# Hypergraph convolution with two norms on 8 cores: start of TensorE, spread of the biases, small steps of the norms and issue of the loads rearranged

### What does this kernel compute?

```python
def hypergraph_conv(x, adj, W, b):
    N, C, _ = adj.shape
    H = (adj != 0).astype(x.dtype)
    w = adj.reshape(N, -1)[:, :C]
    xw = jnp.einsum('ncd,hd->nch', x, W)
    Dn = jnp.einsum('nce,ne->nc', H, w)
    Dn = jnp.where(Dn > 0, 1.0 / Dn, 0.0)
    Be = H.sum(axis=1)
    Be = jnp.where(Be > 0, 1.0 / Be, 0.0)
    m = Be[:, :, None] * jnp.einsum('nce,nch->neh', H, xw)
    out = Dn[:, :, None] * jnp.einsum('nce,neh->nch', H, m)
    return out + b
...
h = jax.nn.relu(hypergraph_conv(x, adj, W1, b1))
h = layer_norm(h, gamma, beta)
y = hypergraph_conv(h, adj, W2, b2)
...
x = _layernorm(x + (y + x), axis=-1)
```

### What does the change do?

TensorE starts with 9 filler pairs (5 before), and the product that spreads b1 stands behind S of graph 0, in place of one filler pair. Both biases are spread with 128 rows: VectorE clears the tile, the load fills its first row. The load of the biases moves from SyncE to ScalarE. SyncE waits for an earlier load before it issues most later ones. GpSimd takes over the addition of epsilon to the variances and the shift of the outer norm (in two steps) from VectorE. The lists of all four engines are reordered.

```diff
-    WARM_UPS = 5
+    WARM_UPS = 9
...
             sp.dma_start(adj_in[:, 0, 0], adj_t[0, :, 0]).then_inc(first_adj_loaded[0], 16)
-            sp.dma_start(b_row[:], b1_b2.partition_broadcast(1)).then_inc(b_loaded, 16)
             load_x(0)
             load_adj(1)
+
+            sp.wait_ge(first_adj_loaded[0], 16)
             load_w1(0)
+            sp.wait_ge(x_loaded[0], 16)
             load_w1(1)
             load_x(1)
+            sp.wait_ge(adj_loaded[1], 16)
             load_adj(2)
+            sp.wait_ge(w1_loaded[0], 16)
             load_x(2)
+            sp.wait_ge(w1_loaded[1], 16)
             load_adj(3)
+            sp.wait_ge(x_loaded[1], 16)
             load_x(3)
+            sp.wait_ge(adj_loaded[2], 16)
             sp.dma_start(w2_in[:], w2).then_inc(w2_loaded, 16)
+            sp.wait_ge(x_loaded[2], 16)
             sp.dma_start(gamma_all[:], gamma.partition_broadcast(P)).then_inc(gamma_loaded, 16)
+            sp.wait_ge(adj_loaded[3], 16)
             sp.dma_start(beta_all[:], beta.partition_broadcast(P)).then_inc(beta_loaded, 16)
...
             def hidden_rstd(n):
+                for b in range(B):
+                    pool.wait_ge(mvh_made[b], n + 1)
+                pool.tensor_scalar(var_h[:, n], mv_h[:, n, :, 1], EPS, None, ALU.add).then_inc(varh_made, 1)
                 pool.wait_ge(varh_made, n + 1)
                 pool.tensor_tensor(rstd_h[:, n], var_h[:, n], minus_half[:], ALU.pow).then_inc(rstdh_made, 1)
...
+            def out_shift(n):
+                pool.tensor_scalar(minus_mean_o[:, n], mv_o[:, n, :, 0], -1.0, None, ALU.mult).then_inc(minus_mean_made, 1)
+                pool.wait_ge(minus_mean_made, n + 1)
+                pool.wait_ge(rstdo_made, n + 1)
+                pool.tensor_tensor(shift_o[:, n], minus_mean_o[:, n], rstd_o[:, n], ALU.mult).then_inc(shift_made, 1)
+
             def last_out_rstd(b):
+                pool.wait_ge(mvo_made, tile(N - 1, b))
+                pool.tensor_scalar(var_o[:, N - 1, b:b + 1], mv_o[:, N - 1, b, 1:2], EPS * HALF * HALF, None,
+                                   ALU.add).then_inc(last_varo_made, 1)
...
             act.dma_start(adj_in[:, 0, 1], adj_t[0, :, 1]).then_inc(first_adj_loaded[1], 16)
+            act.wait_ge(rows_cleared, 1)
+            act.dma_start(b_rows[0:1], b1_b2.partition_broadcast(1)).then_inc(b_loaded, 16)
...
             cut_w1(0)
             cut_w1(1)
+            cut_x(1)
             cut_a(0)
+            keep_b1()
             cut_s(1)
-            cut_x(1)
...
+            dve.memset(b_rows[:], 0.0).then_inc(rows_cleared, 1)
             make_h(0, 0)
             make_h(0, 1)
             invert_counts(0)
-            cut_factor_hi(0)
             scale_edges_hi(0, 0)
             scale_edges_hi(0, 1)
+            cut_factor_hi(0)
...
-                pe.matmul(z_ps[:, 1], ones[0:1, :], b_row[:, 0:DH], start=True, stop=True).then_inc(b1_spread, 1)
+                pe.matmul(z_ps[:, 1], ones[:], b_rows[:, 0:DH], start=True, stop=True).then_inc(b1_spread, 1)
...
             stay_warm(WARM_UPS)
-            spread_b1()
             both_ways_hi(0, 0)
             both_ways_hi(0, 1)
             both_ways_lo(0, 0)
             both_ways_lo(0, 1)
-            stay_warm(1)
+            spread_b1()
             gather_x_hi(0, 0)
             stay_warm(2)
             gather_x_lo(0, 0)
             both_ways_hi(1, 0)
             gather_x_hi(0, 1)
+            both_ways_lo(1, 0)
+            gather_x_lo(0, 1)
             both_ways_hi(1, 1)
-            gather_x_lo(0, 1)
-            both_ways_lo(1, 0)
+            spread_b2()
             both_ways_lo(1, 1)
-            spread_b2()
```

More of the change, by code:

```diff
@@ L50, in hypergraph_kernel @@
         g_lo = sb("g_lo", [P, HB, D], f32r)
-        b_row = sb("b_row", [1, DH + D])
+        b_rows = sb("b_rows", [P, DH + D])
         b1_all = sb("b1_all", [P, DH])
@@ L97, in hypergraph_kernel @@
         rstd_o = sb("rstd_o", [P, N, B])
+        minus_mean_o = sb("minus_mean_o", [P, N, B])
         shift_o = sb("shift_o", [P, N, B])
@@ L118, in hypergraph_kernel @@
         w2_loaded = sem("w2_loaded")
+        rows_cleared = sem("rows_cleared")
         b_loaded = sem("b_loaded")
@@ L182, in hypergraph_kernel @@
         rstdo_made = sem("rstdo_made")
+        minus_mean_made = sem("minus_mean_made")
         shift_made = sem("shift_made")
@@ L273, in out_rstd @@
             def out_rstd(n):
+                pool.wait_ge(mvo_made, B * (n + 1))
+                pool.tensor_scalar(var_o[:, n], mv_o[:, n, :, 1], EPS * HALF * HALF, None, ALU.add).then_inc(varo_made, 1)
                 pool.wait_ge(varo_made, n + 1)
                 pool.tensor_tensor(rstd_o[:, n], var_o[:, n], minus_half[:], ALU.pow).then_inc(rstdo_made, 1)
+            def out_shift(n):
[3 more added lines that the diff above has]
+                pool.tensor_tensor(shift_o[:, n], minus_mean_o[:, n], rstd_o[:, n], ALU.mult).then_inc(shift_made, 1)
             def last_out_rstd(b):
+                pool.wait_ge(mvo_made, tile(N - 1, b))
+                pool.tensor_scalar(var_o[:, N - 1, b:b + 1], mv_o[:, N - 1, b, 1:2], EPS * HALF * HALF, None,
+                                   ALU.add).then_inc(last_varo_made, 1)
                 pool.wait_ge(last_varo_made, b + 1)
@@ L298, in _ @@
             cut_row0(3)
+            widen_beta(0)
             cut_x(3)
-            widen_beta(0)
+            widen_beta(1)
             make_skip(0)
-            widen_beta(1)
             hidden_rstd(0)
+            make_skip(1)
             cut_y(0, 0)
-            make_skip(1)
+            cut_y(0, 1)
             hidden_rstd(1)
-            cut_y(0, 1)
+            make_skip(2)
+            make_skip(3)
             cut_y(1, 0)
-            make_skip(2)
             cut_y(1, 1)
@@ L312, in _ @@
             out_rstd(0)
-            make_skip(3)
+            out_shift(0)
             hidden_rstd(3)
@@ L317, in _ @@
             cut_y(3, 0)
+            out_rstd(1)
             cut_y(3, 1)
-            out_rstd(1)
+            out_shift(1)
             out_rstd(2)
+            out_shift(2)
             last_out_rstd(0)
@@ L423, in _ @@
             cut_s(0, 0)
+            cut_row0(1)
             cut_s(0, 1)
-            cut_row0(1)
-            keep_b1()
             scale_edges_hi(1, 0)
@@ L430, in _ @@
             cut_w1(1)
+            cut_x(1)
             cut_a(0)
+            keep_b1()
             cut_s(1)
-            cut_x(1)
             cut_row0(2)
             halve_b2()
+            cut_row0(3)
             scale_edges_hi(2, 0)
             scale_edges_hi(2, 1)
-            cut_row0(3)
             cut_x(2)
@@ L441, in _ @@
             scale_edges_hi(3, 0)
+            relu(0, 0)
+            cut_s(2)
+            scale_edges_hi(3, 1)
             cut_x(3)
-            cut_s(2)
-            cut_t(0, 0)
-            scale_edges_hi(3, 1)
+            relu(0, 1)
+            hidden_mean(0)
             centre_gain(0)
             centre_gain(1)
+            cut_a(2)
+            cut_t(0, 0)
             cut_g(0)
             cut_g(1)
-            cut_a(2)
+            cut_s(3)
             cut_t(0, 1)
-            cut_s(3)
-            relu(0, 0)
-            relu(0, 1)
             relu(1, 0)
-            hidden_mean(0)
             cut_t(1, 0)
@@ L459, in _ @@
             relu(1, 1)
-            hidden_mean(1)
-            hidden_squares(1)
+            cut_a(3)
             cut_y(0, 0)
@@ L464, in _ @@
             cut_y(0, 1)
-            cut_a(3)
+            hidden_mean(1)
+            hidden_squares(1)
             relu(2, 0)
@@ L469, in _ @@
             relu(2, 1)
+            cut_y(1, 1)
+            hidden_mean(2)
+            relu(3, 0)
             cut_t(2, 1)
-            hidden_mean(2)
-            cut_y(1, 1)
             hidden_squares(2)
-            relu(3, 0)
             cut_t(3, 0)
@@ L477, in _ @@
             hidden_mean(3)
-            cut_t(3, 1)
             hidden_squares(3)
             cut_y(2, 0)
+            normalise_out(0, 0)
             cut_y(2, 1)
-            normalise_out(0, 0)
+            cut_t(3, 1)
             cut_y(3, 0)
+            normalise_out(0, 1)
             cut_y(3, 1)
-            normalise_out(0, 1)
             normalise_out(1, 0)
@@ L568, in hidden_moments @@
                 dve.bn_aggr(mv_h[:, n, 0], bn_h[:, n]).then_inc(mvh_made[0], 1)
[L570 to L573, removed]
             def cut_t(n, b):
@@ L606, in out_moments @@
                 dve.bn_aggr(mv_o[:, n, b], bn_o[:, n, b]).then_inc(mvo_made, 1)
[L608 to L620, removed]
             def normalise_last_out(b):
@@ L666, in _ @@
             make_h(1, 1)
+            invert_counts(1)
             clamp_degrees(0)
-            invert_counts(1)
-            invert_degrees(0)
             cut_factor_hi(1)
             cut_s(0, 0)
+            invert_degrees(0)
             cut_s(0, 1)
+            node_scale(0)
             cut_factor_lo(1)
-            node_scale(0)
```

(150 more changed lines are left out.)

### What does the profiler show before the change?

One profiled execution on the slowest core, in us unless ns is written; L12 is line 12 of the kernel. 1 busy time (PEld: TensorE's weight loads), 2 busy tenths in 40 slices (PEclk: granted clock), 3 DMA queues, 4 the chain that ended last, 5 costly groups with the idle time before them and its releaser, 6 DMA issues.

```text
span 60.3 us, 1112 instructions; the slowest of 8 cores (59.7 to 60.3 us)
## 1 busy us (share of the span) xinstructions
PE 52.6 (87%) x334; PEld 46.8 (78%) x334; DVE 46.0 (76%) x142; ACT 34.3 (57%) x79; POOL 26.3 (44%) x42
## 2 busy tenths in 40 slices
PE   3989999999999998999999999999999999971000
PEld 3942979968899876999899998998999999960000
DVE  0069496029996999999987999939989799799610
ACT  2624099166546938799992644308965945414800
POOL 4110011955454630009540796004924999384700
PEclk9999999999999999999999999999999999999655
DMA  0669999997400000000000000000000000022184
GB/s 0 147 122 228 188 332 362 345 323 268 122 0 0 5 0 0 11 5 0 0 0 0 0 0 0 11 0 0 0 0 0 0 0 0 11 82 92 69 299 154
DMA packets 2743, 4.79 MB, mean 79 GB/s; under 512 B 305, under 2 KB 817, under 8 KB 2738
## 3 DMA queue, kind: packets, MB, share of 16 engines
q1 hardware_dynamic: 2594, 4.59, 25.9%
q10 hardware_dynamic: 144, 0.13, 0.6%
HBM read 3.67 MB, written 1.05 MB: 78 GB/s over the span
## 4 chain that ended last, share of the span: by engine, by line
PE 64%; DVE 11%; POOL 8%; DMA 4%; ACT 3%; issue 3%; POOLq 1%; SPq 1%; DVEq 0%
PE z_ps L791 15%; PE y_ps L791 12%; PE a_ps L791 11%; PE s_ps L791 9%; POOL y_lo L270 5%; DMA b_row<-b_b 4%; DVE gain L631 4%; PE t_ps L885 4%; PE o_ps L791 3%; PE z_ps L801 3%; PE s_ps L885 1%; PE o_ps L797 1%; POOLq L29 1%; POOL rstd_h L266 1%; DVE t_lo L577 1%
## 5 line engine op out<-in xcount | busy, mean ns | idle before, releaser
L270 POOL TENSOR_TENSOR y_lo<-y_all,y_hi 128x256 fp32r<-128x256 f32 x8 | 5.8, 740 | 7.7 <-ACT y_hi L403 7.7
L403 ACT ACTIVATE y_hi<-y_all 128x256 fp32r<-128x256 f32 x8 | 3.3, 414 | 5.9 <-DVE y_all L588 5.9
L495 DVE TENSOR_SCALAR_CACHE_REDUCE HT<-adj_in 128x256 fp32r<-128x256 f32 x8 | 3.0, 414 | 4.3 <-DMA adj_in<-adj_t 4.3
L559 DVE SCALAR_TENSOR_TENSOR pre<-z_ps,dn,b_all 128x512 f32<-128x512 f32 x8 | 5.9, 743 | 0.2 <-PE z_ps L791 0.2
L242 POOL TENSOR_TENSOR x_lo<-x_in,x_hi 128x512 fp32r<-128x512 f32 x3 | 4.1, 1369 | 4.4 <-ACT x_hi L347 4.4
L547 DVE TENSOR_TENSOR a_lo<-a_ps,a_hi 128x512 fp32r<-128x512 f32 x4 | 2.7, 683 | 3.5 <-ACT a_hi L370 3.5
L256 POOL TENSOR_TENSOR skip<-x_in,b_all 128x512 f32<-128x512 f32 x4 | 5.2, 1299 | 0.0
L791 PE MATMUL z_ps<-w1t_hi,a_hi 128*128 128x512 f32 x16 | 5.0, 406 | 0.0
L797 PE MATMUL o_ps<-ones 128*128 128x128 f32 x16 | 4.2, 430 | 1.0 <-POOL ones L282 1.0
L791 PE MATMUL z_ps<-w1t_hi,a_lo 128*128 128x512 f32 x16 | 5.0, 406 | 0.0
L791 PE MATMUL z_ps<-w1t_lo,a_hi 128*128 128x512 f32 x16 | 5.0, 395 | 0.0
(11 more groups left out here) (120 smaller groups left out, 159.5 us busy)
## 6 DMA issues: line engine op xcount, KB each, us to landing
x_in<-x SPq DMA_DIRECT2D x4, 256.0 KB, 7.3
adj_in<-adj_t SPq DMA_DIRECT2D x3, 256.0 KB, 7.3
out<-res SPq DMA_DIRECT2D x3, 256.0 KB, 2.1
w1t_in<-w1t SPq DMA_DIRECT2D x2, 256.0 KB, 6.9
w_in<-w SPq DMA_DIRECT2D x1, 512.0 KB, 8.9
gamma_all<-gamma SPq DMA_DIRECT2D x1, 256.0 KB, 8.9
beta_all<-beta SPq DMA_DIRECT2D x1, 256.0 KB, 9.3
out<-res SPq DMA_DIRECT2D x2, 128.0 KB, 2.0
```

Of the source, the lines that this page charges most:

```text
L270: pool.tensor_tensor(y_lo[:, n, b], y_all[:, n % RING, b], read(y_hi[:, n, b]), ALU.subtract).then_inc(ylo_made, 1)
L403: act.activation(y_hi[:, n, b], y_all[:, n % RING, b], ACT.Copy).then_inc(yhi_made, 1)
L495: dve.tensor_scalar(HT[:, n, e], adj_in[:, n, e], 0.0, FEW, ALU.not_equal, ALU.add, accum_out=counts[:, n, e:e + 1]).then_inc(ht_made, 1)
L559: dve.scalar_tensor_tensor(out=pre[:, n % RING, b], in0=z_ps[:, b], scalar=dn[:, n, b:b + 1], in1=b1_all[:], op0=ALU.mult, op1=ALU.add).th ...
```

### How fast was the old version?

| what | value |
|---|---|
| time, median of 2 runs | 63.07 us (62.73 to 63.41) |
| the profiled execution's own time | 62.38 us |
| its span, slowest core | 60.3 us (cores 59.7 to 60.3) |
| TensorE busy | 52.6 us, 87% |
| VectorE / ScalarE / GpSimd busy | 46.0 / 34.3 / 26.3 us |
| mean granted clock | 0.960 to 0.982 |

### What happened to the run time?

The kernel now needs 4.5% less time.

The changed kernel took 59.92 us (median of 11 runs, 59.54 to 61.06) against 63.12 us for the kernel before (10 runs): a ratio of 0.9553, 95% interval 0.9494 to 0.9612, so 4.5% faster. The profiled execution took 60.52 us, with spans of 57.1 to 58.6 us on the eight cores (59.7 to 60.3 before).

A forecast was written before the change was run, and what follows sets the result against it. Behind the first stage TensorE was taken to bound the kernel; 2.0 us gained at the start less 0.2 us lost at the end, loads and middle even, net 1.8 us, gave 61.3 us, range 59.9 to 62.8.

The forecast's parts named there:

- The start: Up to the first product of z: earlier S, faster S and faster products behind it, 2.0 us gained in sum.
- the three terms of the forecast: At the start: first S 0.3 us earlier, its second half at double rate 0.4 less, products behind it 1.3 less.
- the fast rate: TensorE's 2.4 GHz level at the start, expected at about 7 us instead of 11.7.
- the new order of the middle: Reordered work behind the start: taken as neutral, no gain or loss, since TensorE was busy for all 7.00 us from 28.
- The tail: End of the kernel: GpSimd takes the small additions, more steps queue before its last power, 0.2 us lost, an estimate.
- The paced loads: Loads at the start: early ones get a larger share, but x(1) is cut ahead of a(0) on ScalarE; taken as even.
- the forecast's worst case: Paced loads make adjacency 2 or gain late, fast level no sooner, GpSimd's queue delays the last tile: about 63.5 us.

The follow-up runs named there:

- The new start alone: Kernel before with nine filler pairs, b1 product behind the first S, both biases with 128 rows loaded by ScalarE; loads, lists, small steps as before: ratio 0.9739.

### Why was the prediction right, and where its sum missed?

**The main cause is the earlier fast rate of TensorE, by nine filler pairs and the b1 product behind the first S.** The forecast was 61.3 us; measured were 59.92 us, inside the range of 59.9 to 62.8 by 0.02 us, which is luck, and the gain of 4.5%, about 2.8 us, is more than the 1.8 us that had been summed. With the old start put back into the changed kernel, the time was 62.64 us, 0.4% under the kernel before: nearly the whole gain was gone. The new start alone, put into the kernel before, gave 61.0 us in the two executions that its ratio rests on, 2.6% faster (1.9 to 3.3).

**The start, forecast at 2.0 us, was right in size.** The first product of z (the first that uses W1) starts 1.87 us earlier by the medians of the cores (13.16 to 11.29 us). On core 6 it is 2.24 us, and the three terms of the forecast can be compared: the first S was to start 0.3 us earlier and did by 0.26 (5.72 to 5.46); S was to become 0.4 us shorter and did by 0.39 (2.03 to 1.64); the products behind it were to gain 1.3 us and gained the remaining 1.59. One step within it was off: the fast rate was expected at about 7 us and came earlier. In the changed kernel the 18 filler instructions end at 4.6 to 5.2 us (5.5 in the forecast), and the first half of S, which starts at 5.0 to 5.9 us, runs fast on six of the eight cores (0.73 us for its four products against 1.23 before). S gains less from that than it could, since on these six cores TensorE then waits 0.2 us for VectorE's low part of the scaled edges. The profile grants a clock of 1.00 throughout that stretch in both kernels, so only the distance of the products tells the two levels apart: 256 columns in 0.215 us (0.43 for two, at 10.43 us in the kernel before) are 1.2 GHz, in 0.12 us (0.24 for two, at 10.27 us in the changed kernel) 2.4 GHz. The Trainium skill, "TensorE: Matmul & The Clock Gate", section "What's actually happening", gives 1.2 and 2.4 GHz as the two states and the lower one as the default; the kernel before agrees, with 0.215 us first and 0.12 us later.

**The fillers and the place of b1 had to come together.** The forecast summed them as one and was right to. Moving the b1 product alone left a hole of 1.6 to 2.2 us and gave 62.37 us (0.4% faster); nine pairs alone, with the one-row product ahead of S, gave 63.88 us (2.1% slower), since on three cores all fillers and the product ran slow and z started at 13.7 to 15.0 us. Whether the one row or the place of the product did that was not separated.

**The step that failed: "the new order of the middle I take as neutral, since TensorE has no holes to fill".** From the first product of z to the last product of all it took 39.87 us against 40.66 on core 6, 0.79 us less (0.74 by the medians of the cores). TensorE was busy for all of the stretch that the forecast had looked at, but not elsewhere: in the kernel before it stood 0.28 us at 23.1 us for VectorE's low part of S and 0.31 us at 53.1 us for GpSimd's low part of y, in the changed kernel only 0.19 us for the latter. With the small steps of the norms back on VectorE and all else as changed, the middle was 40.65 us again and the time 61.0 us, by the ratios 2.0% of the kernel before (1.25 us) above the changed kernel. The trace shows the path of that loss. In VectorE's list the addition to the variance, 0.16 us, stood behind an operation that waited for TensorE's z, so the power on GpSimd that needs it started at 31.31 us instead of 29.83; VectorE waited 0.51 us for the power before it could read y, and TensorE waited for y to be read, 0.43 us later than with the step on GpSimd. A second such wait brought the lag to 0.79 us. With the step on GpSimd the power follows it at once, and VectorE never waits for it. How much hangs on where in VectorE's list the steps stand was not tried; they stood as in the kernel before, relative to the moments.

**The tail, forecast as a loss of 0.2 us, came out even.** GpSimd's added steps do lengthen the way from the last product to VectorE's last operation, by 0.68 us (2.87 to 3.55). The stores give 0.65 back: the outputs of graph 2 are ready 0.75 us before that operation instead of just as it begins, and the first of the last two stores leaves ahead of it instead of behind it. The sum had no term for the stores.

**The paced loads, taken as even, were even in the time.** Without SyncE's waits the changed kernel took 59.98 us. But one part of the forecast's worst case, that waits between the loads let the gain arrive late, did occur on one core of the profiled execution: VectorE waited 1.9 us for gamma, TensorE 0.76 us for what stood behind that wait, and this core's span was 58.6 us against 57.1 to 57.8 on the others. Without the waits between the loads no core waited for gamma.

In all, the medians of the cores show 1.87 us at the start, 0.74 in the middle, a loss of 0.68 up to VectorE's last operation and a gain of 0.72 behind it: 2.65 us, and the median of the spans fell by 2.65 (59.95 to 57.3).

**What stays open:** the new start alone (2.6%) and the rest alone (the changed kernel with the old start, 0.4%) make 3.0%; together they made 4.5%. By the spans of the cores most of this gap closes. Averaged over the executions that the ratios rest on, the median core ran for 59.85 us in the kernel before, 58.48 with the new start alone, 59.11 with the rest alone and 57.59 with both: 1.37 and 0.74 us against 2.26. What is left lies outside the spans. The device time was longer than the slowest core's span by 2.07 us in the kernel before, by 2.59 with the rest alone and by 1.88 in the changed kernel, and no trace shows what fills that time. With the small steps back on VectorE it was 2.25 us, so some 0.4 of those 1.25 us are of this kind too.

Two differences in the moment of z have a reason in the traces. With the new start, z starts 0.4 us earlier under the new lists than under the old ones (11.29 against 11.67): under the old lists TensorE waits another 0.2 to 0.4 us ahead of z on every core, for VectorE's low part of S or ScalarE's scaled edges of graph 1; under the new lists only one core has such a wait, of 0.2 us. With the old start, z starts 0.5 us later under the new lists (13.64 against 13.16), but there the fast rate came later on several cores, at about 12.7 us on the last one, against about 11.9 in the kernel before; where it came at the same moment, 9.7 to 9.8 us, z starts at 12.54 under the new lists and at 12.71 under the old.

### What carries over to other kernels?

Read TensorE's rate from the distance of equal products, in every kernel's first microseconds: a stretch that is full by the profile may run at half the rate. Fill the wait for the first operands without a hole and with products on all rows, and keep narrow products behind the first real work (this case shows the whole to pay, not the rows apart from the place). When TensorE's row looks full, look at every stretch of it, and for small steps that a longer operation of another engine hangs on: if they stand in VectorE's list behind something that waits for TensorE, the delay comes back to TensorE. Move them to an engine with slack, even if each takes longer there.

### What was not expected of the hardware?

- A product on one row ahead of S was harmless where the rate was already fast, and went with a late rise of the rate where it was not. In one execution, with nine filler pairs ahead of it, it took 1.12 us on a core where the fillers had become fast (3.92 us for 18), and z started at 11.95; on a core where they had not (4.21 us) it took 2.07 us, the products behind it stayed at the slow rate until about 13 us, and z started at 14.99.
- The moment at which the rate rises differs between cores of one execution of the changed kernel: the 18 fillers took 3.63 us on core 5, 4.21 on core 0, where the first products of S still were slow (1.20 us for four). The Trainium skill, "TensorE: Matmul & The Clock Gate", section "What's actually happening", says that the number of slow products at the start varies from run to run of one kernel; here the traces show it from core to core of one execution.
- A small step was dearer on GpSimd (the addition to two variances takes 0.23 us; on VectorE 0.16) and still better placed there, by 2% of the time. The Trainium skill, "Perfetto Trace Analysis", section "Optimizing Scalar/DVE Operations", warns that moving work between VectorE and GpSimd might not help, as they share a port; here the measurement says that it helped, by a ratio of 0.9553 against 0.9753 to the kernel before (59.92 and 61.0 us).
- Pacing shortened the way of a load from issue to landing, from a median of 6.1 us without the waits to 4.3 for x and from 6.5 to 4.5 for the adjacency (core 6), and left the time where it was (59.98 and 59.92 us): a load that landed sooner after its issue was also issued later, gamma at 13.0 us instead of 8.0. Gamma landed 6.7 us after its issue at 11.9 us on core 2, late enough to stop VectorE.
